# Graph layer: all of Z's products in two parts, sums and small steps moved to ScalarE, GpSimd reordered

## The chip, the core and the metric

One NeuronCore of a Trainium2 chip runs the whole program. The metric is the device time of one execution in microseconds (us). The kernel before was timed three times: median 223.59 us, from 223.0 to 224.91.

The engines are named as the profile names them: PE is TensorE (matrix products and transposes), DVE is VectorE, ACT is ScalarE, POOL is GpSimd, SP is SyncE, which only issues DMAs here.

## What is computed

There are 16 graphs of 512 nodes with 128 features. For a graph with features `x` (512 x 128) and one dense adjacency `A` (512 x 512), seven relations are formed, and the layer takes their maximum, adds a bias and `x` itself, and normalizes each row:

```python
A_list = [A, A, shifted, A.T, A.T, shifted.T, eye]
HW     = x @ W[r, :128] + W_edges[r] @ W[r, 128:]      # per relation r
out    = max over r of (A_list[r] @ HW[r]) + b
y      = x + out
result = (y - mean(y)) / sqrt(var(y) + 1e-5)           # per node, over the features
```

All data are float32. `shifted` is the identity rolled by one row.

## The kernel before

The kernel reorders the products: it first forms Y = A x and Z = A^T x (as 128 x 512 tiles, features on the partitions) and multiplies by the weights afterwards, so the two relations that share an adjacency share its product. The constant part of HW, times the row or column sums of A, is added by short products with 32 rows (`outer_sums`, L728). The three relations without A (`X_RELS`) use x alone.

**Two parts.** To run a float32 product as fast float32r products, an operand v is split: `v_hi` is v rounded to float32r, `v_lo = v - v_hi`. `product` (L669 to L673) then does three products: hi*hi, hi*lo, lo*hi. ScalarE makes the `_hi` tiles (an ACTIVATE with Copy, L302 for `a_hi`, L310 for `at_hi`, whose accumulator also gives the sums of A's rows, followed by a read of the accumulator); GpSimd or VectorE makes the `_lo` tiles by a subtraction of two tiles in SBUF: `a_lo` on GpSimd (L561), `at_lo` of chunks 0 and 1 on VectorE (L436) and of chunks 2 and 3 on GpSimd (L567), `x_lo` on GpSimd (L573).

**Chunks.** A tile of A is four chunks of 128 x 512. Of Z's four chunk products, chunks 1, 2, 3 (`SPLIT_Z`) go in two parts, chunk 0 (`WHOLE_Z`) goes as one float32 product straight from `a` and `xs` (L685). Y uses the transposed chunks `at`, which VectorE makes by 32 x 32 transposes of a second copy of A in blocks (L430).

**The order.** There is no planner: each engine has its queue written out, and semaphores tie them together. For graph g from 1 to 15 (graphs 0 and 1 have shorter ways at the start):

- TensorE: Z's products of g; transposes of x(g+1) (L654); transposes back of the maximum of g-1 (L661); Y's products of chunks 0, 1 (`y_first_split`, which waits for VectorE's `at_lo`); a transpose of the sums (`transpose_sums`, L667, which waits for GpSimd's `sum_parts` and VectorE's `zt_lo`); three relations of x; Y's products of chunks 2, 3; `finish`, with the outer sums and four relations.
- VectorE: transposes of chunks 2, 3 of A(g) (L430); `at_lo` of chunks 0, 1 (L436); `zt_lo` (L446); residual, statistics and means of g-1 (L476, L485, L490); `xt_lo` (L441); two maxima (L460); transposes of chunks 0, 1 of A(g+1); `yt_lo` (L450); four maxima (L463, L467).
- ScalarE: `at_hi` of chunks 2, 3; `zt_hi` (L332); `xt_hi` (L322); `a_hi` of chunk 2 of g+1; `x_hi`; four `sum_rows` (L346) with `best` (L355, relation 0 and its constant) between them; two DMA issues; `a_hi` of chunk 3; `yt_hi` (L337); `at_hi` of chunks 0, 1 of g+1; `a_hi` of chunk 0; the normalized output `o` of g-1 in four pieces (L361); `a_hi` of chunk 1 of g+2.
- GpSimd: `a_lo` of chunk 1 of g+1; the sums (L583 rounds them, L588 and L592 lay out remainder and rounded part); `at_lo` of chunks 2, 3; `x_lo` of g+1; the normalization of g-1 (L604 variance plus epsilon, L606 negated mean, L610 `rstd` by a power, L613 `shift`); `a_lo` of chunks 2, 3 of g+1; `xb` = x + bias of g+1 (L599).
- SP: loads of `a`, blocks and `xs` of g+3, the store of g-1. A buffer of `a` (three of them) was free again when Z's products that read it were done (`z_mm`).

Of the kernel before, what the change touches and what calls it, by code (L numbers as in the profile page):

```python
# [10 lines left out]
F32 = mybir.dt.float32  # L11
F32R = mybir.dt.float32r
ACT = mybir.ActivationFunctionType
ALU = mybir.AluOpType
# [8 lines left out]
Q = 32  # L23


WHOLE_Z, SPLIT_Z = (0,), (1, 2, 3)
SPLIT_Y_VECTOR, SPLIT_Y_GPSIMD = (0, 1), (2, 3)


# [8 lines left out]
def graph_layer(nc, x, adj, W, W_edges, b, tables_d, out):  # L38
# [22 lines left out]
    with ctx:  # L61
# [27 lines left out]
        c_col = sb("c_col", [P, len(X_RELS)])  # L89
        bias = sb("bias", [P, C, OUT])  # L90
        neg_half = sb("neg_half", [P, C])
        zeros = sb("zeros", [P, 2 * C])
        eps = sb("eps", [P, C])

        blocks = ring("blocks", 3, [P, NODES // Q, P])
# [13 lines left out]
        sum_parts = ring("sum_parts", 2, [P, P])  # L109
        o = ring("o", 2, [P, C, OUT])  # L110

        sums_hi = sb("sums_hi", [P, 2 * C], F32R)
        sum_rows = sb("sum_rows", [P, NODES], F32R)
        zt_hi = sb("zt_hi", [P, NODES], F32R)
        zt_lo = sb("zt_lo", [P, NODES], F32R)
# [110 lines left out]
        def _(sp):  # L226
            def load_a(g, halves=(0, 1)):
                for s in a_hi_done:
                    after(sp, s, g - 2)
                after(sp, a_lo_done, len(SPLIT_Z) * (g - 3))  # L230
                after(sp, z_mm, g - 2)
                if g == 3:
                    sp.wait_ge(at0_tr, C)
                for e in halves:
                    sp.dma_start(a[g % 3][e:P:2], adj_d[g][e]).then_inc(a_in[g % 3], 16)
# [6 lines left out]
            def load_x(g, halves=(0, 1)):  # L242
                after(sp, x_lo_done, g - 3)
                after(sp, xt_tr, g - 2)
                after(sp, xb_done, g - 2)
                after(sp, z_mm, g - 2)
                if g in (3, 4):
                    sp.wait_ge(y_mm, g - 2)
                for e in halves:
                    sp.dma_start(xs[g % 3][e:P:2], x_d[g][e]).then_inc(x_in[g % 3], 16)  # L250
# [38 lines left out]
        def _(act):  # L289
# [5 lines left out]
            def split_a(g, j):  # L295
                if g == 0:
                    act.wait_ge(a0_in[j], 16)
                else:
                    act.wait_ge(a_in[g % 3], a_loads(g))
                    after(act, z_mm, g - 1)  # L300
                    after(act, parts_done, 2 * (g - 1))
                act.activation(a_hi[g % 2][:, j, :], a[g % 3][:, j, :], ACT.Copy,  # L302
                               accum_out=sums[g % 2][:, j:j + 1]).then_inc(a_hi_done[j], 1)

            def split_at(g, k):
                act.wait_ge(at_tr, C * (g - 1) + k + 1)
                if k == 0:
                    after(act, y_mm, g - 1)
                    after(act, parts_done, 2 * (g - 1))
                act.activation(at_hi[g % 2][:, k, :], at[g % 2][:, k, :], ACT.Copy,  # L310
                               accum_out=sums[g % 2][:, C + k:C + k + 1]).then_inc(at_hi_done, 1)

# [11 lines left out]
            def round_x(g):  # L324
                act.wait_ge(x_in[g % 3], loads(g, 3, 2))
                after(act, y_mm, g - 1)
                act.activation(x_hi[g % 2][:], xs[g % 3][:], ACT.Copy).then_inc(x_hi_done, 1)

            def split_z(g):
                act.wait_ge(z_mm, g + 1)  # L330
# [40 lines left out]
            for k in range(C):  # L371
                drain_at(k)
            split_xt(0)
            split_z(0)
            act.wait_ge(w_in, 16)
            act.activation(w_hi[:], w[:], ACT.Copy).then_inc(w_hi_done, 1)
# [13 lines left out]
            for g in range(1, GRAPHS):  # L390
                more = g + 1 < GRAPHS
                for k in OWN:
                    split_at(g, k)
                split_z(g)
                if more:
                    split_xt(g + 1)
                    if g == 1:
                        split_a(g + 1, 1)
                    split_a(g + 1, 2)
                    round_x(g + 1)  # L400
                spread_sums(g, (0, 1))
                start_max(g)
                spread_sums(g, (2, 3))
                if g + 2 < GRAPHS:
                    load_blocks(g + 2)
                if more:
                    split_a(g + 1, 3)
                split_y(g)
                if more:
                    for k in AHEAD:  # L410
                        split_at(g + 1, k)
                    split_a(g + 1, 0)
                normalize(g - 1)
                if g + 2 < GRAPHS:
                    split_a(g + 2, 1)
            normalize(GRAPHS - 1, LAST_ON_SCALAR)
            for n, j in enumerate(LAST_ON_SCALAR):
                act.wait_ge(o_done, C * (GRAPHS - 1) + n + 1)
# [3 lines left out]
        def _(dve):  # L422
# [71 lines left out]
            for n in range(2):  # L494
                dve.memset(sum_parts[n][:], 0.0).then_inc(pads_done, 1)
            dve.memset(neg_half[:], -0.5).then_inc(pads_done, 1)
            dve.memset(zeros[:], 0.0).then_inc(pads_done, 1)
            dve.memset(eps[:], EPS).then_inc(pads_done, 1)
            dve.wait_ge(tables_in, 16)
            for n in range(4):  # L500
# [56 lines left out]
        def _(pool):  # L557
# [17 lines left out]

            def split_sums(g):
                n = 2 * C
                for s in a_hi_done:
                    pool.wait_ge(s, g + 1)
                pool.wait_ge(at_hi_done if g else at0_done, C * max(g, 1))  # L580
                after(pool, parts_done, 2 * g)
                after(pool, sums_tr, g - 1)
                pool.tensor_tensor(sums_hi[:], sums[g % 2][:], zeros[:], ALU.add).then_inc(sums_hi_done, 1)  # L583
                pool.wait_ge(sums_hi_done, g + 1)

                parts = sum_parts[g % 2][:].rearrange("p (b a n) -> p b a n", a=2, n=n)
                remainders = sum_parts[g % 2][:].rearrange("p (r b a n) -> p r b a n", r=4, b=2, a=2)[:, :, 0, 1, :]
                pool.tensor_tensor(remainders,  # L588
                                   sums[g % 2][:].rearrange("p (a n) -> p a n", a=1).to_broadcast([P, 4, n]),
                                   sums_hi[:].bitcast(F32).rearrange("p (a n) -> p a n", a=1).to_broadcast([P, 4, n]),  # L590
                                   ALU.subtract).then_inc(parts_done, 1)
                pool.tensor_copy(parts[:, :, 0, :],  # L592
                                 sums_hi[:].bitcast(F32).rearrange("p (a n) -> p a n", a=1).to_broadcast([P, 8, n])
                                 ).then_inc(parts_done, 1)

            def add_bias(g):
                pool.wait_ge(x_in[g % 3], loads(g, 3, 2))
# [1 line left out]
                pool.tensor_tensor(xb[g % 2][:], xs[g % 3][:], (bias if g else xb[0])[:], ALU.add).then_inc(xb_done, 1)  # L599

            def scale_and_shift(g):
                pool.wait_ge(mean_done, C * (g + 1))
                after(pool, rstd_done, g)
                pool.tensor_tensor(var_eps[:], mean_var[:, :, 1], eps[:], ALU.add).then_inc(var_done, 1)  # L604
                after(pool, shift_done, g)
                pool.tensor_tensor(neg_mean[:], zeros[:, 0:C], mean_var[:, :, 0], ALU.subtract  # L606
                                   ).then_inc(neg_mean_done, 1)
                after(pool, o_done, C * g)
                pool.wait_ge(var_done, g + 1)
                pool.tensor_tensor(rstd[:], var_eps[:], neg_half[:], ALU.pow).then_inc(rstd_done, 1)  # L610
                pool.wait_ge(neg_mean_done, g + 1)
                pool.wait_ge(rstd_done, g + 1)
                pool.tensor_tensor(shift[:], neg_mean[:], rstd[:], ALU.mult).then_inc(shift_done, 1)  # L613
# [4 lines left out]
            pool.dma_start(w_edge[:], W[:, FEAT:K_ALL, :].rearrange("r d o -> d r o")).then_inc(edges_in, 16)  # L618
            pool.wait_ge(w_hi_done, 1)
            pool.tensor_tensor(w_lo[:], w[:], w_hi[:].bitcast(F32), ALU.subtract).then_inc(w_lo_done, 1)  # L620
            pool.wait_ge(pads_done, 5)
            split_sums(0)
            split_x(1)
            split_a(1, 1)
            split_a(1, 2)
            split_a(1, 3)
            pool.wait_ge(bias_in, 48)
            add_bias(0)
            add_bias(1)

            for g in range(1, GRAPHS):
                if 1 < g < GRAPHS - 1:
                    split_a(g + 1, 1)
                split_sums(g)
                for k in SPLIT_Y_GPSIMD:
                    split_at(g, k)
                if g == 1:
                    split_a(g + 1, 1)
                if g + 1 < GRAPHS:
                    split_x(g + 1)  # L640
                scale_and_shift(g - 1)
                if g + 1 < GRAPHS:
                    split_a(g + 1, 2)
                    split_a(g + 1, 3)
                    add_bias(g + 1)
            scale_and_shift(GRAPHS - 1)

        @block.tensor
        def _(pe):
# [12 lines left out]
                op.then_inc(back_tr, 1)  # L662

            def transpose_sums(g):
                pe.wait_ge(parts_done, 2 * (g + 1))
                pe.wait_ge(zt_lo_done, g + 1)
                pe.transpose(z_ps[:, 0:P], sum_parts[g % 2][:], ident).then_inc(sums_tr, 1)  # L667

# [9 lines left out]
            def z_products(g):  # L678
                pe.wait_ge(x_lo_done, g)
                pe.wait_ge(sum_rows_done, C * g)  # L680
                for n, j in enumerate(SPLIT_Z):
                    pe.wait_ge(a_lo_done, len(SPLIT_Z) * (g - 1) + n + 1)
                    product(z_ps[:], x_parts(g, j), (a_hi[g % 2][:, j, :], a_lo[g % 2][:, n, :]), n == 0, False)
                for j in WHOLE_Z:
                    op = pe.matmul(z_ps[:], xs[g % 3][:, j, :], a[g % 3][:, j, :], start=False, stop=j == WHOLE_Z[-1])  # L685
                op.then_inc(z_mm, 1)

            def y_whole(g, chunks, stop):
# [126 lines left out]
```

## Time and profile before

| what | us |
|---|---|
| median of three runs | 223.59 |
| lowest and highest run | 223.0, 224.91 |
| the profiled execution, its own time | 221.69 |
| span of its trace, first to last instruction | 219.9 |
| busy: TensorE, VectorE | 205.4, 186.9 |
| busy: GpSimd, ScalarE | 175.2, 171.1 |

The profile comes from one execution. A row of the timeline reads: start in us from the span's start, length in us, engine, line, operation, output<-inputs, shapes, how many were merged (x2), and in brackets the idle time ahead of it with what ended it. A row's length runs from the instruction's start to its end, with any time that it stands still inside; instructions of one engine overlap a little, so the advance of a queue is read from start to start.

### The profile page before, as it was taken

To read this page: it belongs to the slowest core of one execution; us is meant where nothing else is said; L and a number is where in the kernel's file an instruction comes from. 1 tells how busy PE (TensorE), PEld (TensorE's weight loads), DVE (VectorE), ACT (ScalarE), POOL (GpSimd) and SP (SyncE) were. 2 spreads that over 40 slices of the span, in tenths; PEclk is the share of its full clock that TensorE was granted. 3 is DMA by queue.
4 is the path that set the end of the run, shared out by engine and by line. 5 is a ranking of instruction groups with operands and counts; after the bars stand their busy time and mean duration, and the time that the engine had idled before them with its cause. 6 is when DMAs were issued, how large, how long until landed. Compare 5 with 4: busy or idle time off the path is not lost.

```text
span 219.9 us, 3892 instructions
## 1 busy us (share of the span) xinstructions
PE 205.4 (93%) x937; PEld 151.2 (69%) x937; DVE 186.9 (85%) x396; ACT 171.1 (78%) x463; POOL 175.2 (80%) x226
## 2 busy tenths in 40 slices
PE   6698989999999999999999999999999999999940
PEld 2285746777877777777777777777778777777720
DVE  3133779999999999999999999999999999999771
ACT  2485678878989888989889888989899898886601
POOL 3006959999898989898998989898998989896602
PEclk9999999999999999999999999999999999999995
DMA  5999999999799999999799999999899944101011
GB/s 181 283 210 271 319 293 266 257 284 216 214 172 240 217 205 218 190 259 235 229 173 212 222 191 236 199 254 199 230 183 233 225 102 95 51 0 48 1 48 48
DMA packets 59989, 42.37 MB, mean 193 GB/s; under 512 B 2688, under 2 KB 51712, under 8 KB 59968
## 3 DMA queue, kind: packets, MB, share of 16 engines
q1 hardware_dynamic: 42880, 32.71, 65.4%
q10 hardware_dynamic: 16960, 9.18, 22.3%
q0 software_dynamic: 128, 0.26, 0.5%
q8 instruction: 7, 0.11, 0.3%
q14 instruction: 14, 0.11, 0.2%
HBM read 37.94 MB, written 4.19 MB: 192 GB/s over the span
## 4 chain that ended last, share of the span: by engine, by line
PE 80%; DVE 8%; ACT 4%; DMA 3%; issue 2%; SPq 1%; POOL 1%; ACTq 0%; DVEq 0%; POOLq 0%
PE rel_ps L671 11%; PE rel_ps L673 10%; PE rel_ps L672 10%; PE y_ps L671 6%; PE y_ps L673 6%; PE y_ps L672 6%; PE z_ps L685 5%; PE z_ps L672 4%; PE z_ps L673 4%; PE z_ps L671 4%; DMA a<-in_adj_dram 3%; PE back_ps L661 3%; PE rel_ps L728 3%; DVE best L463 3%; PE xt_ps L654 3%
## 5 line engine op out<-in xcount | busy, mean ns | idle before, releaser
L561 POOL TENSOR_TENSOR a_lo<-a,a_hi 128x512 fp32r<-128x512 f32 x45 | 57.6, 1296 | 1.8 <-ACT a_hi L302 1.8
L310 ACT ACTIVATE at_hi<-at 128x512 fp32r<-128x512 f32 x60 | 37.3, 624 | 12.0 <-DVE at L430 12.0
L302 ACT ACTIVATE a_hi<-a 128x512 fp32r<-128x512 f32 x64 | 40.0, 626 | 4.7 <-DMA a<-in_adj_dram 3.9
L430 DVE STREAM_TRANSPOSE at<-blocks 128x512 f32<-128x512 f32 x60 | 39.3, 693 | 0.0
L567 POOL TENSOR_TENSOR at_lo<-at,at_hi 128x512 fp32r<-128x512 f32 x30 | 38.3, 1298 | 0.0
L463 DVE TENSOR_TENSOR best<-rel_ps,best 128x512 f32<-128x512 f32 x48 | 32.9, 686 | 3.3
L361 ACT ACTIVATE o<-t,shift,rstd 128x128 f32<-128x128 f32 x62 | 25.5, 483 | 6.8 <-POOL shift L613 6.8
L460 DVE SCALAR_TENSOR_TENSOR best<-rel_ps,c_col,best 128x512 f32<-128x512 f32 x32 | 24.0, 750 | 5.8 <-PE rel_ps L673 3.7
L671 PE MATMUL y_ps<-at_hi,x_hi 128*128 128x512 f32 x58 | 23.9, 412 | 0.3 <-DVE at_lo L436 0.3
L346 ACT ACTIVATE sum_rows<-z_ps,masks 128x128 fp32r<-128x128 f32 x64 | 20.6, 387 | 2.9 <-PE z_ps L667 2.0
L673 PE MATMUL y_ps<-at_hi,x_lo 128*128 128x512 f32 x58 | 22.7, 392 | 0.0
L672 PE MATMUL y_ps<-at_lo,x_hi 128*128 128x512 f32 x58 | 22.7, 392 | 0.0
L436 DVE TENSOR_TENSOR at_lo<-at,at_hi 128x512 fp32r<-128x512 f32 x28 | 22.6, 847 | 0.0
L337 ACT ACTIVATE yt_hi<-y_ps 128x512 fp32r<-128x512 f32 x16 | 9.6, 599 | 14.9 <-PE y_ps L673 12.6
L671 PE MATMUL rel_ps<-xt_hi,w_hi 128*128 128x512 f32 x48 | 20.7, 431 | 0.0
L599 POOL TENSOR_TENSOR xb<-xs,bias 128x512 f32<-128x512 f32 x15 | 19.5, 1300 | 0.0
L573 POOL TENSOR_TENSOR x_lo<-xs,x_hi 128x512 fp32r<-128x512 f32 x15 | 19.5, 1298 | 0.0
L673 PE MATMUL rel_ps<-xt_hi,w_lo 128*128 128x512 f32 x48 | 19.1, 397 | 0.0
L672 PE MATMUL rel_ps<-xt_lo,w_hi 128*128 128x512 f32 x48 | 18.9, 394 | 0.0
L673 PE MATMUL z_ps<-a_hi,x_lo 128*128 128x512 f32 x45 | 17.8, 396 | 0.0
L672 PE MATMUL z_ps<-a_lo,x_hi 128*128 128x512 f32 x45 | 17.8, 395 | 0.0
L583 POOL TENSOR_TENSOR sums_hi<-sums,zeros 128x8 fp32r<-128x8 f32 x16 | 6.6, 410 | 13.9 <-ACT at_hi L310 13.8
(88 smaller groups left out, 503.0 us busy)
## 6 DMA issues: line engine op xcount, KB each, us to landing
a<-in_adj_dram SPq DMA_DIRECT2D x29, 512.0 KB, 7.2
blocks<-in_adj_dram SPq DMA_DIRECT2D x30, 256.0 KB, 8.8
blocks<-in_adj_dram ACTq DMA_DIRECT2D x30, 256.0 KB, 9.9
xs<-in_x_dram SPq DMA_DIRECT2D x31, 128.0 KB, 9.0
out_dram<-o SPq DMA_DIRECT2D x30, 128.0 KB, 3.8
a<-in_adj_dram ACTq DMA_DIRECT2D x2, 256.0 KB, 5.6
a<-in_adj_dram SPq DMA_DIRECT2D x2, 256.0 KB, 5.7
a<-in_adj_dram ACTq DMA_DIRECT2D x1, 512.0 KB, 9.6
```

The lines of the kernel that those rows point to most:

```text
L302: act.activation(a_hi[g % 2][:, j, :], a[g % 3][:, j, :], ACT.Copy, accum_out=sums[g % 2][:, j:j + 1]).then_inc(a_hi_done[j], 1)
L310: act.activation(at_hi[g % 2][:, k, :], at[g % 2][:, k, :], ACT.Copy, accum_out=sums[g % 2][:, C + k:C + k + 1]).then_inc(at_hi_done, 1)
L361: act.activation(o[g % 2][:, j, :], t[:, j, :], ACT.Identity, bias=shift[:, j:j + 1], scale=rstd[:, j:j + 1]).then_inc(o_done, 1)
L430: dve.transpose(at[g % 2][:, k, :], blocks[g % 3][:].rearrange("p i (h k e) -> p k i h e", k=C, e=2)[:, k]).then_inc(at_tr, 1)
L436: dve.tensor_tensor(at_lo[g % 2][:, k, :], at[g % 2][:, k, :], at_hi[g % 2][:, k, :].bitcast(F32), ALU.subtract).then_inc(at_lo_v, 1)
L460: op = dve.scalar_tensor_tensor(out=best[:], in0=ps, scalar=c_col[:, q:q + 1], in1=best[:], op0=ALU.add, op1=ALU.max)
L463: op = dve.tensor_tensor(best[:], ps, best[:], ALU.max)
L561: pool.tensor_tensor(a_lo[g % 2][:, SPLIT_Z.index(j), :], a[g % 3][:, j, :], a_hi[g % 2][:, j, :].bitcast(F32), ALU.subtract).then_inc(a_l ...
L567: pool.tensor_tensor(at_lo[g % 2][:, k, :], at[g % 2][:, k, :], at_hi[g % 2][:, k, :].bitcast(F32), ALU.subtract).then_inc(at_lo_g, 1)
L671: pe.matmul(ps, wh, vh, start=start, stop=False)
L672: pe.matmul(ps, wh, vl, start=False, stop=False)
L673: return pe.matmul(ps, wl, vh, start=False, stop=stop)
```

## The change

- Chunk 0 of Z goes in two parts too, last of the four. So GpSimd makes a fourth `a_lo` a graph, at the end of its loop, and the float32 product L685 goes.
- The sums: ScalarE rounds them (`round_sums`, behind `zt_hi`), writing the rounded part straight into its eight places; GpSimd makes only the remainder.
- The normalization: ScalarE does variance plus epsilon and the negated mean (`constants`, behind `best`), GpSimd only `rstd` and `shift`.
- GpSimd's order in loop g: `a_lo`(g+1,1), `at_lo`(g,2), the remainder of the sums, `at_lo`(g,3), `x_lo`(g+1), `a_lo`(g+1,2), `rstd` and `shift`, `a_lo`(g+1,3), `xb`(g+1), `a_lo`(g+1,0).
- SP's loads into a buffer of `a` or `xs` no longer wait for `z_mm`, except for graph 3.

```diff
-WHOLE_Z, SPLIT_Z = (0,), (1, 2, 3)
+SPLIT_Z = (1, 2, 3, 0)
...
                 after(sp, a_lo_done, len(SPLIT_Z) * (g - 3))
-                after(sp, z_mm, g - 2)
                 if g == 3:
+                    sp.wait_ge(z_mm, 1)
                     sp.wait_ge(at0_tr, C)
...
+            def round_sums(g):
+                n = 2 * C
+                for s in a_hi_done:
+                    act.wait_ge(s, g + 1)
+                act.wait_ge(at_hi_done if g else at0_done, C * max(g, 1))
+                act.wait_ge(pads_done, 4)
+                after(act, sums_tr, g - 1)
+                after(act, parts_done, g - 1)
+                parts = sum_parts[g % 2][:].bitcast(F32R).rearrange("p (b a n) -> p b a n", a=2, n=n)
+                act.activation(parts[:, :, 0, :], sums[g % 2][:].rearrange("p (a n) -> p a n", a=1).to_broadcast([P, 8, n]),
+                               ACT.Copy).then_inc(sums_hi_done, 1)
+
+            def constants(g):
+                act.wait_ge(mean_done, C * (g + 1))
+                after(act, rstd_done, g)
+                act.activation(var_eps[:], mean_var[:, :, 1], ACT.Identity, bias=eps[:, 0:1]).then_inc(var_done, 1)
+                after(act, shift_done, g)
+                act.activation(neg_mean[:], mean_var[:, :, 0], ACT.Copy, scale=-1.0).then_inc(neg_mean_done, 1)
...
             split_xt(0)
+            round_sums(0)
             split_z(0)
...
                 split_z(g)
+                round_sums(g)
...
                 start_max(g)
+                constants(g - 1)
                 spread_sums(g, (2, 3))
...
+            constants(GRAPHS - 1)
             normalize(GRAPHS - 1, LAST_ON_SCALAR)
...
             def split_sums(g):
                 n = 2 * C
-                for s in a_hi_done:
-                    pool.wait_ge(s, g + 1)
-                pool.wait_ge(at_hi_done if g else at0_done, C * max(g, 1))
-                after(pool, parts_done, 2 * g)
+                pool.wait_ge(sums_hi_done, g + 1)
                 after(pool, sums_tr, g - 1)
-                pool.tensor_tensor(sums_hi[:], sums[g % 2][:], zeros[:], ALU.add).then_inc(sums_hi_done, 1)
...
-                pool.tensor_copy(parts[:, :, 0, :],
...
             def scale_and_shift(g):
-                pool.wait_ge(mean_done, C * (g + 1))
-                after(pool, rstd_done, g)
-                pool.tensor_tensor(var_eps[:], mean_var[:, :, 1], eps[:], ALU.add).then_inc(var_done, 1)
-                after(pool, shift_done, g)
-                pool.tensor_tensor(neg_mean[:], zeros[:, 0:C], mean_var[:, :, 0], ALU.subtract
-                                   ).then_inc(neg_mean_done, 1)
...
             split_a(1, 3)
+            split_a(1, 0)
...
                 if 1 < g < GRAPHS - 1:
                     split_a(g + 1, 1)
+                split_at(g, SPLIT_Y_GPSIMD[0])
                 split_sums(g)
-                for k in SPLIT_Y_GPSIMD:
-                    split_at(g, k)
+                split_at(g, SPLIT_Y_GPSIMD[1])
                 if g == 1:
                     split_a(g + 1, 1)
                 if g + 1 < GRAPHS:
                     split_x(g + 1)
+                    split_a(g + 1, 2)
                 scale_and_shift(g - 1)
                 if g + 1 < GRAPHS:
-                    split_a(g + 1, 2)
                     split_a(g + 1, 3)
                     add_bias(g + 1)
+                    split_a(g + 1, 0)
...
-                    product(z_ps[:], x_parts(g, j), (a_hi[g % 2][:, j, :], a_lo[g % 2][:, n, :]), n == 0, False)
-                for j in WHOLE_Z:
-                    op = pe.matmul(z_ps[:], xs[g % 3][:, j, :], a[g % 3][:, j, :], start=False, stop=j == WHOLE_Z[-1])
+                    op = product(z_ps[:], x_parts(g, j), (a_hi[g % 2][:, j, :], a_lo[g % 2][:, n, :]), n == 0,
+                                 j == SPLIT_Z[-1])
```

## Rows read from the trace of the kernel before

**Rows 1.** The page: busy us, share of the span, instructions.

```profile
PE 205.4 (93%) x937; PEld 151.2 (69%) x937; DVE 186.9 (85%) x396; ACT 171.1 (78%) x463; POOL 175.2 (80%) x226
```

**Rows 2.** Stretches: busy us (count) of PE, PEld, DVE, ACT, POOL; PEclk, DMA share, GB/s.

```profile
101.00:113.20 12.20, 12.20 (x58) 9.27 (x57) 11.73 (x25) 10.65 (x31) 11.26 (x15) 1.00 0.99 215
186.40:198.60 12.20, 12.20 (x59) 9.28 (x58) 11.73 (x25) 10.64 (x30) 11.19 (x15) 1.00 0.08 23
```

**Rows 3.** Waits between 60 and 205 us: total us, times, longest.

```profile
POOL sums_hi L583 <- ACT at_hi L310: 10.6, 12, 2.1
ACT yt_hi L337 <- PE y_ps L673: 9.9, 12, 1.0
```

**Rows 4.** The chain that ended last, at Z's products of graph 7.

```profile
102.57 0.23 PE z_ps L671
...
103.26 0.86 PE z_ps L685 x2
```

**Rows 5.** Timeline of GpSimd over one loop.

```profile
102.59 1.29 POOL L561 TENSOR_TENSOR a_lo<-a,a_hi 128x512 fp32r<-128x512 f32 x1
104.60 0.49 POOL L583 TENSOR_TENSOR sums_hi<-sums,zeros 128x8 fp32r<-128x8 f32 x1 [0.72 <-ACT at_hi L310]
105.17 0.25 POOL L588 TENSOR_TENSOR sum_parts<-sums,sums_hi 128x32 f32<-128x32 f32 x1
...
105.56 2.57 POOL L567 TENSOR_TENSOR at_lo<-at,at_hi 128x512 fp32r<-128x512 f32 x2
...
109.32 0.22 POOL L604 TENSOR_TENSOR var_eps<-mean_var,eps 128x4 f32<-128x4 f32 x1
...
109.68 1.02 POOL L610 TENSOR_TENSOR rstd<-var_eps,neg_half 128x4 f32<-128x4 f32 x1
...
110.99 2.56 POOL L561 TENSOR_TENSOR a_lo<-a,a_hi 128x512 fp32r<-128x512 f32 x2
113.50 1.31 POOL L599 TENSOR_TENSOR xb<-xs,bias 128x512 f32<-128x512 f32 x1
```

**Rows 6.** VectorE, graph 7's pair (first alone, then merged), graph 8's first.

```profile
103.39 1.04 DVE L436 TENSOR_TENSOR at_lo<-at,at_hi 128x512 fp32r<-128x512 f32 x1
...
103.39 1.64 DVE L436 TENSOR_TENSOR at_lo<-at,at_hi 128x512 fp32r<-128x512 f32 x2
...
115.61 0.99 DVE L436 TENSOR_TENSOR at_lo<-at,at_hi 128x512 fp32r<-128x512 f32 x1
```

**Rows 7.** VectorE and GpSimd in graph 15, GpSimd idle until 202.09.

```profile
200.92 0.65 DVE L436 TENSOR_TENSOR at_lo<-at,at_hi 128x512 fp32r<-128x512 f32 x1
...
200.92 1.25 DVE L436 TENSOR_TENSOR at_lo<-at,at_hi 128x512 fp32r<-128x512 f32 x2
...
202.09 0.20 POOL L583 TENSOR_TENSOR sums_hi<-sums,zeros 128x8 fp32r<-128x8 f32 x1 [2.05 <-ACT at_hi L310]
```

**Rows 8.** VectorE's pair (first alone, then merged) and GpSimd in graph 2.

```profile
41.83 1.69 DVE L436 TENSOR_TENSOR at_lo<-at,at_hi 128x512 fp32r<-128x512 f32 x1
...
41.83 2.30 DVE L436 TENSOR_TENSOR at_lo<-at,at_hi 128x512 fp32r<-128x512 f32 x2
...
41.70 1.27 POOL L561 TENSOR_TENSOR a_lo<-a,a_hi 128x512 fp32r<-128x512 f32 x1
43.02 0.56 POOL L583 TENSOR_TENSOR sums_hi<-sums,zeros 128x8 fp32r<-128x8 f32 x1
```

**Rows 9.** ScalarE: accumulator reads that end `a_hi`(8,1) and `at_hi`(7,2).

```profile
102.21 0.19 ACT L302 ACTIVATION_READ_ACCUMULATOR a_hi<-a 128x1 f32 x1
...
103.46 0.19 ACT L310 ACTIVATION_READ_ACCUMULATOR at_hi<-at 128x1 f32 x1
```

**Rows 10.** Groups by line and shape, ScalarE: busy us, mean ns, idle before.

```profile
L346 ACT ACTIVATE sum_rows<-z_ps,masks 128x128 fp32r<-128x128 f32 x64 | 20.6, 387 | 2.9 <-PE z_ps L667 2.0
L302 ACT ACTIVATION_READ_ACCUMULATOR a_hi<-a 128x1 f32 x64 | 12.5, 195 | 0.0
```

**Rows 11.** The chain that ended last, ScalarE in graph 1.

```profile
30.76 0.62 ACT xt_hi L322
```

More of the change, by code:

```diff
@@ L91, in graph_layer @@
         neg_half = sb("neg_half", [P, C])
-        zeros = sb("zeros", [P, 2 * C])
         eps = sb("eps", [P, C])
@@ L110, in graph_layer @@
         o = ring("o", 2, [P, C, OUT])
-        sums_hi = sb("sums_hi", [P, 2 * C], F32R)
         sum_rows = sb("sum_rows", [P, NODES], F32R)
@@ L245, in load_x @@
                 after(sp, xb_done, g - 2)
-                after(sp, z_mm, g - 2)
+                if g == 3:
+                    sp.wait_ge(z_mm, 1)
                 if g in (3, 4):
@@ L300, in split_a @@
                     after(act, z_mm, g - 1)
-                    after(act, parts_done, 2 * (g - 1))
+                    after(act, parts_done, g - 1)
                 act.activation(a_hi[g % 2][:, j, :], a[g % 3][:, j, :], ACT.Copy,
@@ L308, in split_at @@
                     after(act, y_mm, g - 1)
-                    after(act, parts_done, 2 * (g - 1))
+                    after(act, parts_done, g - 1)
                 act.activation(at_hi[g % 2][:, k, :], at[g % 2][:, k, :], ACT.Copy,
@@ L327, in round_x @@
                 act.activation(x_hi[g % 2][:], xs[g % 3][:], ACT.Copy).then_inc(x_hi_done, 1)
+            def round_sums(g):
[5 more added lines that the diff above has]
+                after(act, sums_tr, g - 1)
+                after(act, parts_done, g - 1)
+                parts = sum_parts[g % 2][:].bitcast(F32R).rearrange("p (b a n) -> p b a n", a=2, n=n)
[7 more added lines that the diff above has]
+                act.activation(neg_mean[:], mean_var[:, :, 0], ACT.Copy, scale=-1.0).then_inc(neg_mean_done, 1)
             def split_z(g):
@@ L496, in _ @@
             dve.memset(neg_half[:], -0.5).then_inc(pads_done, 1)
-            dve.memset(zeros[:], 0.0).then_inc(pads_done, 1)
             dve.memset(eps[:], EPS).then_inc(pads_done, 1)
@@ L577, in split_sums @@
                 n = 2 * C
-                for s in a_hi_done:
-                    pool.wait_ge(s, g + 1)
-                pool.wait_ge(at_hi_done if g else at0_done, C * max(g, 1))
-                after(pool, parts_done, 2 * g)
+                pool.wait_ge(sums_hi_done, g + 1)
                 after(pool, sums_tr, g - 1)
-                pool.tensor_tensor(sums_hi[:], sums[g % 2][:], zeros[:], ALU.add).then_inc(sums_hi_done, 1)
-                pool.wait_ge(sums_hi_done, g + 1)
-                parts = sum_parts[g % 2][:].rearrange("p (b a n) -> p b a n", a=2, n=n)
                 remainders = sum_parts[g % 2][:].rearrange("p (r b a n) -> p r b a n", r=4, b=2, a=2)[:, :, 0, 1, :]
@@ L589, in split_sums @@
                                    sums[g % 2][:].rearrange("p (a n) -> p a n", a=1).to_broadcast([P, 4, n]),
-                                   sums_hi[:].bitcast(F32).rearrange("p (a n) -> p a n", a=1).to_broadcast([P, 4, n]),
+                                   sum_parts[g % 2][:, 0:n].rearrange("p (a n) -> p a n", a=1).to_broadcast([P, 4, n]),
                                    ALU.subtract).then_inc(parts_done, 1)
-                pool.tensor_copy(parts[:, :, 0, :],
-                                 sums_hi[:].bitcast(F32).rearrange("p (a n) -> p a n", a=1).to_broadcast([P, 8, n])
-                                 ).then_inc(parts_done, 1)
             def add_bias(g):
@@ L620, in _ @@
             pool.tensor_tensor(w_lo[:], w[:], w_hi[:].bitcast(F32), ALU.subtract).then_inc(w_lo_done, 1)
-            pool.wait_ge(pads_done, 5)
+            pool.wait_ge(pads_done, 4)
             split_sums(0)
@@ L664, in transpose_sums @@
             def transpose_sums(g):
-                pe.wait_ge(parts_done, 2 * (g + 1))
+                pe.wait_ge(parts_done, g + 1)
                 pe.wait_ge(zt_lo_done, g + 1)
```

## The prediction

> **What bounds the kernel now.** I read the busy shares first. TensorE is busy 93% of the span, VectorE 85%, GpSimd 80%, ScalarE 78% [rows 1]: four engines near full, so what matters is how they interlock inside one graph. The stretch table says it more sharply. In a loop of 12.20 us (one graph) TensorE is busy 12.20, VectorE 11.73, ScalarE about 10.6, GpSimd about 11.3, at granted clock 1.00, and the row of the DMA-light stretch at the end of the run is the same, so transfers set nothing [rows 2]. The waits then show who has slack: between 60 and 205 us GpSimd waits once per graph, 10.6 us in twelve waits, for ScalarE's last `at_hi`; ScalarE waits for TensorE's Y product [rows 3]. VectorE has no waits in that list, yet it isn't full by work alone: its first `at_lo` (L436) takes 1.04 or 0.99 us in the loop [rows 6] and 0.65 us where GpSimd is idle [rows 7]. That is a wait inside the instruction, and it decides this change.
>
> **The wait that no list shows.** In the loop GpSimd's `a_lo` runs from 102.59 to 103.88 [rows 5]. VectorE's `at_lo` starts at 103.39 and ends at 104.43, which is 0.55 after the `a_lo` [rows 6]: it stood still until GpSimd let go. For graph 2 the overlap is longer and so is the wait: `a_lo` ends at 42.97, `at_lo`, begun at 41.83, ends at 43.52, again 0.55 later [rows 8]. It works the other way too: `sums_hi` takes 0.20 us alone [rows 7], and 0.49 when it starts at 104.60 beside the second `at_lo`; it ends at 105.09, 0.06 after that `at_lo` (103.39 + 1.64 = 105.03) [rows 5, 6]. A GpSimd operation held up so ends 0.06 - 0.20 plus its own length after the `at_lo`: 1.15 us for a 1.29 us one. So the two engines exclude each other. Before, the loop has a hole for the pair of `at_lo`: GpSimd idles 0.72 us ahead of `sums_hi` [rows 5].
>
> The Trainium skill (SBUF — State Buffer, "Who interferes with whom") says that a VectorE instruction with two SBUF inputs and a GpSimd one that reads SBUF exclude each other whole, and that issue order decides which blocks; the rows show the blocking. By that rule the order would be first `at_lo`, GpSimd's waiting `at_lo`, second `at_lo`: 234.8 as forecast below, where the first rival's order gives 228.4.
>
> **TensorE.** The uncut product of chunk 0 takes 0.86 us in the chain, a product in parts 103.26 - 102.57 = 0.69 [rows 4]. It gains 0.17 a graph: 12.20 becomes 12.03 if TensorE still sets the loop.
>
> **GpSimd.** A large subtraction or sum advances the queue by 2.51 / 2 = 1.255 us (110.99 to 113.50) [rows 5]. Before, seven of them (8.79), the three sums (104.60 to 105.56: 0.96) and the normalization (109.32 to 110.99: 1.67) make 11.42. After: eight (10.04), the remainder alone (0.19 of advance, a row of 0.25), normalization from `rstd` on (109.68 to 110.99: 1.31) make 11.54. This leaves 0.49 in a loop of 12.03, if nobody blocks it. But the new order puts `at_lo`(g,2) ahead of the sums, so the hole is filled: `a_lo`(g+1,1), then at once `at_lo`(g,2), just where VectorE wants its pair. Each `at_lo` slipped in between two large operations costs GpSimd 0.55 + 1.15 - 1.255 = 0.45.
>
> **VectorE, the new bound.** From the end of the pair to the next first `at_lo` VectorE takes 115.61 - 105.03 = 10.58, without idle time [rows 6]. Now the pair, with the port free at its start. The first `at_lo` takes 0.65. GpSimd's `at_lo`(g,2) needs `at_hi`(g,2), whose last part ends at 103.46 + 0.19 = 103.65, only 0.26 after the first `at_lo` begins [rows 9, 6]; so it already waits when the first ends, and goes next: +1.15. The second `at_lo` ends 0.55 after it. Would GpSimd really go before the second `at_lo`? Graph 2 shows one such case: `sums_hi`, waiting since 43.02, ended at 43.58, 0.06 after the first `at_lo`, while the second ended only at 44.13 (41.83 + 2.30) [rows 8]. Loop: 10.58 + 0.65 + 1.15 + 0.55 = 12.93, where the pair alone took 1.25 [rows 7]. On top comes what is left of `a_lo`(g+1,1) when the first `at_lo` wants to start. Its `a_hi` ends at 102.40 [rows 9], 0.99 ahead of the `at_lo`; with 1.30 for the `a_lo` and under 0.1 to start it, the `at_lo` is held up by 0.28. The nearer bound below is 0, since ScalarE gets slack in a longer loop. I take 0.1: 13.03 us a loop. GpSimd with two blocks needs 11.54 + 0.90 = 12.44 and fits; TensorE's 12.03 fits and will wait for the second `at_lo`.
>
> From graph 2's first `at_lo` (41.83) to graph 15's (200.92) lie 13 loops in 159.09 us [rows 7, 8]. 13 x 13.03 = 169.4: +10.3. In graph 15 no `a_lo` is left, but `at_lo`(15,2) still goes between the pair, and the second ends 1.10 late; TensorE needs it only some 2 us after the pair begins, so 0.3 to 1.1 reaches the end, I take 0.6.
>
> **ScalarE.** It gets a 128x64 and two 128x4 copies a graph. Bounds: 0.19 (the 128x1 row) to 0.39 (128x128 out of PSUM) each [rows 10], so 0.6 to 1.2 a graph; I take 0.6, as 64 and 4 columns lie near the short row. They hide under ScalarE's wait for the Y product, 9.9 us in 12 waits [rows 3], and under the slack of a longer loop; without this cover they would cost up to 0.4 a loop, as ScalarE has 12.20 - 10.65 of room. Where `constants` waits for the means, the last two `sum_rows`, two DMA issues, `a_hi` and `yt_hi` stand behind it, but the means are there by then. Only at the start does ScalarE lie on the chain (`xt_hi` of graph 2 at 30.76 [rows 11]): the rounding put in front of it costs 0.19 to 0.39, I take 0.25. The end is even: one small step moves from GpSimd to ScalarE, 0.1 either way.
>
> The Trainium skill (ScalarE: Activation LUTs, "What ACT_TABLE_LOAD costs") gives 186 ns + 0.833 ns a column, 93 more for a pointer operand and 93 of overlap; by that the three would be an estimated 0.43 us a graph, not 0.6, and the sum would stay.
>
> **The queues.** SP's loads of `a` and `x` no longer wait for Z's products but for the four `a_lo`; they start about 1 us earlier, with the stores still ahead of them. No wait of the loop is for a transfer, so this counts nothing. The fourth product of Z waits for GpSimd's last operation; the ring that this closes runs from Z's end over `zt_hi`, the rounding and the remainder, then six large operations and the normalization (7.53 + 1.31), and one product (0.69) back to it: with under 1.5 for ScalarE's two steps and the signals, about 11 us, less than the loop.
>
> **Sum.** 10.3 + 0.6 + 0.25 = 11.2. The profiled execution's own time is 221.69 (span 219.9 and 1.8 around it): 232.9. It lies 1.9 under the median of the runs, 223.59, so 234.8 us is forecast, 5% slower.
>
> **First rival: the pair keeps the port.** If VectorE's second `at_lo` follows the first at once, GpSimd is held 0.55 + 0.60 and its next ends 1.15 later: 2.30 instead of 1.255, 11.54 + 1.05 = 12.59 a loop, GpSimd the bound. 13 x 12.59 is +4.6, with the start +4.8: 221.69 + 4.8 + 1.9 = 228.4. Its floor is GpSimd with two single blocks and VectorE's wait hidden, 12.44: +2.6, with the start 226.5. For it: the two stand side by side in the queue. Against it: graph 2.
>
> **Second rival, the other side: TensorE's loop of 12.03.** 13 x 12.03 = 156.4, -2.7, with the start -2.4: 221.2. It holds if the blocks cost GpSimd less than its 0.49 of room, so under 0.24 for each `at_lo`, for instance because the pair falls into a wait for `at_hi`(g,2). For it: GpSimd's own work fits, and VectorE needs 10.58 + 1.25 = 11.83. Against it: 0.45 for each on the rows, and `at_hi`(g,2) comes 0.26 after the pair begins, so no hole of 1.1 us is there.
>
> **Chances.** Forecast 0.62, first rival 0.22, second 0.16. A measurement of this kernel can tell about 1% from no change. The second rival lies at the edge: 0.09 faster by over 1%, 0.07 within; slower 0.84. The low end takes in the first rival to its floor, 226. The high end has 0.28 for 0.1 (+2.3), the late pair whole (+0.5), the start (+0.15) and the spread of the runs (1 us): 239.
>
> **What would show it.** Right: loops of about 13.0 us; the second `at_lo` of L436 at about 1.7 us, the first at 0.65 to 0.9; GpSimd's `at_lo`(g,2) between them; TensorE waiting for `at_lo` ahead of `y_ps`; Z's four products of 0.69. Wrong: an `at_lo` pair of 1.25 us with GpSimd's operation at 2.3 (first rival), or TensorE without a gap in loops of 12.03 (second). If L436 is not blocked by GpSimd's L567 as it is by L561, the forecast falls.

## The result, and the profile after

The kernel after takes 236.41 us (median of runs from 233.09 to 236.99), 1.050 times the kernel before, with a 95% interval from 1.041 to 1.059. It is slower, by the 5% that was forecast, though the median lies 1.6 us above the 234.8 us named. The ratio compares the faster group of each kernel's runs, here 233.09 and 236.04 of four; the two medians alone give 1.057, and the profiled execution, 236.78, is one of the slower two.

The page of the kernel after, busy times and the chain that ended last by engine, and behind them the same chain of the kernel before:

```profile
PE 210.3 (90%) x952; PEld 154.4 (66%) x952; DVE 198.4 (84%) x395; ACT 181.0 (77%) x511; POOL 190.0 (81%) x177
...
DVE 61%; issue 19%; PE 9%; ACT 3%; DMA 3%; DVEq 1%; POOL 0%; ACTq 0%; SPq 0%; POOLq 0%
...
PE 80%; DVE 8%; ACT 4%; DMA 3%; issue 2%; SPq 1%; POOL 1%; ACTq 0%; DVEq 0%; POOLq 0%
```

TensorE is still the fullest engine, but the chain, which ran through it before, now runs through VectorE. The 19% of "issue" are worth a look: this is time in which an engine waited for nothing that the profile shows. In the chain's loop from graph 7 to graph 8 it comes to 2.83 us, and 0.88 of these stand in the second `at_lo`, where the timeline shows it held up; the rest is in pieces of 0.02 to 0.48 us at VectorE's other instructions, which did not get slower (from the end of a pair to the next one 10.51 us, 10.58 before). VectorE's pair of `at_lo` (L460 now) in graph 7, the first alone and then both merged, the first of graph 8, and the first of graphs 2 and 15:

```profile
111.00 0.77 DVE L460 TENSOR_TENSOR at_lo<-at,at_hi 128x512 fp32r<-128x512 f32 x1
...
111.00 2.47 DVE L460 TENSOR_TENSOR at_lo<-at,at_hi 128x512 fp32r<-128x512 f32 x2
...
123.98 0.82 DVE L460 TENSOR_TENSOR at_lo<-at,at_hi 128x512 fp32r<-128x512 f32 x1
...
45.48 1.26 DVE L460 TENSOR_TENSOR at_lo<-at,at_hi 128x512 fp32r<-128x512 f32 x1
...
215.00 0.65 DVE L460 TENSOR_TENSOR at_lo<-at,at_hi 128x512 fp32r<-128x512 f32 x1
```

The pair took 1.64 us [rows 6] and takes 2.47. The first ends at 111.77, the second at 113.47, 1.70 later. From graph 7 to graph 8 pass 12.98 us; from graph 2 to graph 15 169.52 us, 13.04 a loop, where it was 159.09 [rows 7, 8]. GpSimd over the same loop:

```profile
109.92 1.30 POOL L584 TENSOR_TENSOR a_lo<-a,a_hi 128x512 fp32r<-128x512 f32 x1 [0.51 <-ACT a_hi L302]
111.33 1.59 POOL L590 TENSOR_TENSOR at_lo<-at,at_hi 128x512 fp32r<-128x512 f32 x1
112.89 0.69 POOL L604 TENSOR_TENSOR sum_parts<-sums,sum_parts 128x32 f32<-128x32 f32 x1
113.54 1.29 POOL L590 TENSOR_TENSOR at_lo<-at,at_hi 128x512 fp32r<-128x512 f32 x1
...
117.32 1.01 POOL L617 TENSOR_TENSOR rstd<-var_eps,neg_half 128x4 f32<-128x4 f32 x1
...
118.62 1.31 POOL L584 TENSOR_TENSOR a_lo<-a,a_hi 128x512 fp32r<-128x512 f32 x1
...
122.96 1.30 POOL L584 TENSOR_TENSOR a_lo<-a,a_hi 128x512 fp32r<-128x512 f32 x1 [0.54 <-ACT a_hi L302]
```

Read the ends in turn: GpSimd's `a_lo` at 111.22; VectorE's first `at_lo` at 111.77, 0.55 later; GpSimd's `at_lo`, begun at 111.33 but held up, at 112.92, 1.15 later; VectorE's second at 113.47, 0.55 later; the remainder of the sums, begun at 112.89, at 113.58, 0.11 after it, with 0.69 us instead of 0.25 [rows 5]. They take turns, one at a time. The hole of 0.72 us [rows 5] is now a wait of 0.51 for `a_hi`, one operation too early to be of use.

TensorE in the loop, in its waits between 60 and 215 us (total, times, longest), and at Y's second product and Z's last:

```profile
PEld y_ps L680 <- DVE at_lo L460: 11.0, 12, 1.0
...
PE y_ps L680 <- DVE at_lo L460: 5.8, 12, 0.5
POOL a_lo L584 <- ACT a_hi L302: 5.6, 11, 0.5
```

```profile
113.52 0.50 PE L680 MATMUL y_ps<-at_hi,x_hi 128*128 128x512 f32 x1 [0.48 <-DVE at_lo L460]
...
123.61 0.39 PE L680 MATMUL z_ps<-a_hi,x_hi 128*128 128x512 f32 x1
...
124.30 0.60 PE L663 MATMUL xt_ps<-tables,xs 128*128 128x128 f32 x4
```

Chunk 0 of Z now takes 124.30 - 123.61 = 0.69 us for 0.86 [rows 4]. TensorE gained that and waits 0.48 a loop for the second `at_lo`; in the stretch table it is busy 12.35 us of 13.00:

```profile
111.00:124.00 13.00, 12.35 (x60) 9.43 (x59) 12.53 (x26) 11.15 (x33) 12.21 (x12) 1.00 1.14 205
```

**Where the time came from.** The span grew from 219.9 to 234.8, by 14.9 us: 3.65 up to graph 2's first `at_lo` (41.83 to 45.48), 10.43 in the 13 loops, 0.82 from graph 15's first `at_lo` to the end (18.98 to 19.80). Of the first part 3.43 arose before anything that the change touches, at Z's product of graph 0, which ended at 11.18 before and at 14.61 after. In the kernel before, and in the kernel after:

```profile
6.24 1.96 PE L758 MATMUL z_ps<-a,xs 128*128 128x512 f32 x4 [1.00 <-DMA a<-in_adj_dram]
9.20 1.98 PE L758 MATMUL z_ps<-a,xs 128*128 128x512 f32 x4 [1.01 <-DMA a<-in_adj_dram]
```

```profile
8.19 6.42 PE L766 MATMUL z_ps<-a,xs 128*128 128x512 f32 x8 [2.95 <-DMA a<-in_adj_dram]
```

The first chunk of A landed 2 us later, and the eight records took 6.42 us. Both kernels issue the same loads in the same order there. In the five experiments below, whose start is the same up to there, this product ended between 11.13 and 13.96 us; the 11.13 is that of the kernel after with one move inside the loop (`sums_first`):

```profile
9.15 1.98 PE L766 MATMUL z_ps<-a,xs 128*128 128x512 f32 x4 [1.24 <-DMA a<-in_adj_dram]
```

So these 3.4 us are the start's own spread and not the change's. The change's share of this execution is 11.5 us.

### The profile page after: what moved, and what is told of

It is laid out like the page before. It is cut to its first block, busy times and chain, and to the rows that moved or that the text cites. A ratio compares the mean times of both kernels' runs of the same rounds, so it can differ in the third digit from the quotient of the medians.

```text
span 234.8 us, 3940 instructions
## 1 busy us (share of the span) xinstructions
PE 210.3 (90%) x952; PEld 154.4 (66%) x952; DVE 198.4 (84%) x395; ACT 181.0 (77%) x511; POOL 190.0 (81%) x177
## 4 chain that ended last, share of the span: by engine, by line
DVE 61%; issue 19%; PE 9%; ACT 3%; DMA 3%; DVEq 1%; POOL 0%; ACTq 0%; SPq 0%; POOLq 0%
DVE best L487 14%; DVE at L454 13%; DVE at_lo L460 8%; DVE stats L509 5%; DVE best L484 5%; DVE yt_lo L474 4%; DVE zt_lo L470 4%; DVE t L500 4%; DMA a<-in_adj_dram 3%; PE z_ps L766 3%; DVE mean_var L514 2%; PE y_ps L700 2%; DVE best_by_chunk L491 1%; ACT a_hi L302 1%; DVEq L209 1%
## 5 line engine op out<-in xcount | busy, mean ns | idle before, releaser
L584 POOL TENSOR_TENSOR a_lo<-a,a_hi 128x512 fp32r<-128x512 f32 x60 | 77.8, 1300 | 8.2 <-ACT a_hi L302 8.2
L590 POOL TENSOR_TENSOR at_lo<-at,at_hi 128x512 fp32r<-128x512 f32 x30 | 43.2, 1440 | 3.4 <-ACT at_hi L310 2.5
L460 DVE TENSOR_TENSOR at_lo<-at,at_hi 128x512 fp32r<-128x512 f32 x28 | 35.1, 1292 | 0.0
L680 PE MATMUL y_ps<-at_hi,x_hi 128*128 128x512 f32 x58 | 25.4, 438 | 7.2 <-DVE at_lo L460 7.1
L617 POOL TENSOR_TENSOR rstd<-var_eps,neg_half 128x4 f32<-128x4 f32 x16 | 16.2, 1015 | 9.5 <-ACT var_eps L345 9.5
L682 PE MATMUL z_ps<-a_hi,x_lo 128*128 128x512 f32 x60 | 23.5, 392 | 0.0
L680 PE MATMUL z_ps<-a_hi,x_hi 128*128 128x512 f32 x60 | 23.5, 392 | 0.0
L681 PE MATMUL z_ps<-a_lo,x_hi 128*128 128x512 f32 x60 | 23.4, 390 | 0.0
L680 PEld LDWEIGHTS y_ps<-at_hi,x_hi 128*128 128x128 f32 x58 | 10.9, 188 | 14.9 <-DVE at_lo L460 13.2
```

Source lines behind the costliest of these rows:

```text
L460: dve.tensor_tensor(at_lo[g % 2][:, k, :], at[g % 2][:, k, :], at_hi[g % 2][:, k, :].bitcast(F32), ALU.subtract).then_inc(at_lo_v, 1)
L584: pool.tensor_tensor(a_lo[g % 2][:, SPLIT_Z.index(j), :], a[g % 3][:, j, :], a_hi[g % 2][:, j, :].bitcast(F32), ALU.subtract).then_inc(a_l ...
L590: pool.tensor_tensor(at_lo[g % 2][:, k, :], at[g % 2][:, k, :], at_hi[g % 2][:, k, :].bitcast(F32), ALU.subtract).then_inc(at_lo_g, 1)
L680: pe.matmul(ps, wh, vh, start=start, stop=False)
L681: pe.matmul(ps, wh, vl, start=False, stop=False)
L682: return pe.matmul(ps, wl, vh, start=False, stop=stop)
```

## The experiments

The theory: VectorE's pair of `at_lo` and GpSimd's large operations shut each other out, and the new order puts GpSimd's `at_lo`(g,2) between the two of the pair. The rivals: GpSimd's eighth large operation, or ScalarE's new steps, are the load that sets 13.0.

### The remainder ahead of GpSimd's first at_lo (ratio 1.027)

```diff
-                split_at(g, SPLIT_Y_GPSIMD[0])
                 split_sums(g)
+                split_at(g, SPLIT_Y_GPSIMD[0])
                 split_at(g, SPLIT_Y_GPSIMD[1])
```

> The kernel after with one move: GpSimd makes the remainder of the sums ahead of its first at_lo, as before. The work of every engine is that of the kernel after. Theory (VectorE's pair of at_lo and GpSimd's at_lo of chunk 2 shut each other out): GpSimd waits again for the rounded sums where VectorE wants its pair, the pair runs as one, its second at_lo falls from 1.7 to 0.7 us, and GpSimd alone sets the loop: 11.54 + 0.55 + 0.60 + 1.15 - 1.255 = 12.6 us, some 229 us in all. Rival (the work itself, GpSimd's eighth large operation or ScalarE's three steps, sets 13.0): the loop stays 13.0, 235 us or more.

Measured: 1.027 of the kernel before, interval 1.018 to 1.036. GpSimd, then VectorE's pair merged, and the first of the pair in two loops:

```profile
104.30 2.56 POOL L584 TENSOR_TENSOR a_lo<-a,a_hi 128x512 fp32r<-128x512 f32 x2
107.49 0.64 POOL L604 TENSOR_TENSOR sum_parts<-sums,sum_parts 128x32 f32<-128x32 f32 x1 [0.63 <-ACT sum_parts L339]
```

```profile
105.90 2.12 DVE L460 TENSOR_TENSOR at_lo<-at,at_hi 128x512 fp32r<-128x512 f32 x2
...
105.90 1.51 DVE L460 TENSOR_TENSOR at_lo<-at,at_hi 128x512 fp32r<-128x512 f32 x1
...
118.53 1.51 DVE L460 TENSOR_TENSOR at_lo<-at,at_hi 128x512 fp32r<-128x512 f32 x1
```

The pair runs as one: the first `at_lo` ends at 107.41, 0.55 after the second `a_lo` (106.86), the second at 108.02, 0.61 later. The loop is 12.63, where the theory put 12.6. So the same work in another order gives back 0.4 us a loop; a load that sets 13.0 would not. This is the first rival of the prediction, met here as an order of its own: its price of 12.59 was right, its place was not in the kernel after.

### The kernel before with GpSimd's at_lo ahead of the sums (ratio 1.042)

```diff
-                split_sums(g)
-                for k in SPLIT_Y_GPSIMD:
-                    split_at(g, k)
+                split_at(g, SPLIT_Y_GPSIMD[0])
+                split_sums(g)
+                split_at(g, SPLIT_Y_GPSIMD[1])
```

> The kernel before with one move: GpSimd's at_lo of chunk 2 ahead of the sums, nothing else of the change. Theory: the mutual blocking alone makes the loss, so the second at_lo of VectorE takes about 1.7 us and the loop about 13.0 us, 233 to 236 us. Rival (the fourth a_lo on GpSimd, or ScalarE's steps, make the loss): the loop stays at 12.2 us, 223.6 us.

Measured: 1.042, interval 1.033 to 1.052. VectorE's pair (first alone, then merged, then the first of the next graph) and GpSimd:

```profile
111.17 0.77 DVE L436 TENSOR_TENSOR at_lo<-at,at_hi 128x512 fp32r<-128x512 f32 x1
...
111.17 2.46 DVE L436 TENSOR_TENSOR at_lo<-at,at_hi 128x512 fp32r<-128x512 f32 x2
...
124.20 0.78 DVE L436 TENSOR_TENSOR at_lo<-at,at_hi 128x512 fp32r<-128x512 f32 x1
```

```profile
110.10 1.30 POOL L561 TENSOR_TENSOR a_lo<-a,a_hi 128x512 fp32r<-128x512 f32 x1 [0.94 <-ACT a_hi L302]
111.50 1.59 POOL L567 TENSOR_TENSOR at_lo<-at,at_hi 128x512 fp32r<-128x512 f32 x1
113.05 0.65 POOL L583 TENSOR_TENSOR sums_hi<-sums,zeros 128x8 fp32r<-128x8 f32 x1
```

A loop of 13.03, with seven large operations on GpSimd and nothing new on ScalarE; GpSimd even idles 0.94 us a loop. The pair and its neighbour look just as in the kernel after. This one move is enough for the whole loss, and the fourth `a_lo` adds nothing to it in this order. It is not free in every order: with the sums first, the loop is 12.63 us with the fourth `a_lo` (the experiment above) and 12.20 without it (the one below).

### ScalarE's steps alone (ratio 0.997)

The kernel before with `round_sums` and `constants` on ScalarE; Z's chunk 0 whole, GpSimd's order as before.

```diff
+                round_sums(g)
...
+                constants(g - 1)
...
+                pool.wait_ge(sums_hi_done, g + 1)
...
-                pool.tensor_tensor(sums_hi[:], sums[g % 2][:], zeros[:], ALU.add).then_inc(sums_hi_done, 1)
```

> The kernel before with the sums' rounding and the two small steps moved to ScalarE; Z's chunk 0 whole as before, GpSimd's order as before. Theory: no loss, TensorE sets the loop at 12.2 us, 223 to 224 us. Rival (ScalarE's steps cost, through what queues behind them): a loop of more than 12.2, up to 13.0, 226 us or more.

Measured: 0.997, interval 0.992 to 1.002: no difference. The first of VectorE's pair in two loops:

```profile
106.11 0.94 DVE L458 TENSOR_TENSOR at_lo<-at,at_hi 128x512 fp32r<-128x512 f32 x1
...
118.31 0.95 DVE L458 TENSOR_TENSOR at_lo<-at,at_hi 128x512 fp32r<-128x512 f32 x1
```

The loop is 12.20, as before. ScalarE's steps are hidden, and GpSimd's time that they free is not on the path.

### The kernel after with one SBUF input for the pair (ratio 0.986)

VectorE's two `at_lo` subtract a PSUM bank that stands still at that point, not `at_hi`. What Y's chunks 0 and 1 compute is changed by it; the number, length and order of the instructions are not.

```diff
-                dve.tensor_tensor(at_lo[g % 2][:, k, :], at[g % 2][:, k, :], at_hi[g % 2][:, k, :].bitcast(F32),
+                dve.tensor_tensor(at_lo[g % 2][:, k, :], at[g % 2][:, k, :], rel_ps[3][:],
                                   ALU.subtract).then_inc(at_lo_v, 1)
```

> The kernel after, with VectorE's two at_lo subtracting a PSUM bank instead of at_hi, so that they have one input in SBUF and not two; this changes what Y's first two chunks compute. Work, order and waits stay. Theory: without the second SBUF input the pair isn't blocked, each at_lo takes about 0.68 us, TensorE sets the loop at 12.03 to 12.1 us, 221 to 222 us plus what the start adds. Rival (order, work or waits of the change set 13.0, not the blocking): the loop stays 13.0, 235 us.

Measured: 0.986, interval 0.980 to 0.992. VectorE's pair in two loops, and GpSimd beside the first:

```profile
104.61 1.26 DVE L460 TENSOR_TENSOR at_lo<-at,rel_ps 128x512 fp32r<-128x512 f32 x2
...
116.59 1.25 DVE L460 TENSOR_TENSOR at_lo<-at,rel_ps 128x512 fp32r<-128x512 f32 x2
```

```profile
102.31 2.60 POOL L584 TENSOR_TENSOR a_lo<-a,a_hi 128x512 fp32r<-128x512 f32 x2
104.93 1.29 POOL L590 TENSOR_TENSOR at_lo<-at,at_hi 128x512 fp32r<-128x512 f32 x1
```

The pair takes 1.26 us although GpSimd's `a_lo` ends only at 104.91 and its `at_lo` starts at once and takes its 1.29. The loop is 11.98 here, TensorE's own pace: in the stretch table it is busy 12.00 us of 12.00. With all else of the change in place, the second SBUF input alone makes the difference between 12.0 and 13.0 us. The Trainium skill (SBUF — State Buffer, "Who interferes with whom") states this rule, that a VectorE instruction with at most one SBUF input, outside its two-port modes, does not contend with GpSimd; here the trace agrees: 1.26 us for two.

### rstd beside the pair (ratio 0.993)

If a large operation of GpSimd must not stand there, one that reads little may: `rstd` reads 128x4. `rstd` and `shift` of a graph are done one loop later, between `a_lo`(g+1,1) and the remainder; `t` gets a second buffer, and `o` is made and stored one loop later.

```diff
                     split_a(g + 1, 1)
-                split_at(g, SPLIT_Y_GPSIMD[0])
+                if g > 1:
+                    scale_and_shift(g - 2)
                 split_sums(g)
+                split_at(g, SPLIT_Y_GPSIMD[0])
                 split_at(g, SPLIT_Y_GPSIMD[1])
...
-                scale_and_shift(g - 1)
...
-        t = sb("t", [P, C, OUT])
+        t = ring("t", 2, [P, C, OUT])
...
-                if g > 0:
-                    store(g - 1)
+                if g > 1:
+                    store(g - 2)
```

> The kernel after, with rstd and shift of a graph done one loop later, on GpSimd between a_lo of chunk 1 and the remainder of the sums, the place where VectorE wants its pair; t gets a second buffer, o is made and stored one loop later. Same results, same work. Theory: the pair and rstd's 1.02 us run side by side if rstd holds no SBUF port while it computes; then VectorE's second at_lo is back at 0.7 us, only the rest of a_lo is waited for (0.3), and TensorE sets a loop of 12.05 to 12.2: 221 to 223.5 us, 1.5% to 0 faster than before. If rstd holds the port for its whole length, the first at_lo takes 1.9 us or more and the loop is 12.5 or longer, 228 us. Rival to the theory (the eighth large operation is too much for GpSimd in any order): 12.5 or longer, without a long at_lo.

Measured: 0.993, interval 0.988 to 0.998: less than 1% below the kernel before, and well below the kernel after. GpSimd, then VectorE's pair (first alone, merged, first of the next graph):

```profile
103.44 2.58 POOL L590 TENSOR_TENSOR a_lo<-a,a_hi 128x512 fp32r<-128x512 f32 x2
105.96 1.49 POOL L623 TENSOR_TENSOR rstd<-var_eps,neg_half 128x4 f32<-128x4 f32 x1
107.59 0.20 POOL L626 TENSOR_TENSOR shift<-neg_mean,rstd 128x4 f32<-128x4 f32 x1
107.74 0.25 POOL L610 TENSOR_TENSOR sum_parts<-sums,sum_parts 128x32 f32<-128x32 f32 x1
```

```profile
105.70 0.86 DVE L466 TENSOR_TENSOR at_lo<-at,at_hi 128x512 fp32r<-128x512 f32 x1
...
105.70 1.47 DVE L466 TENSOR_TENSOR at_lo<-at,at_hi 128x512 fp32r<-128x512 f32 x2
...
117.70 0.89 DVE L466 TENSOR_TENSOR at_lo<-at,at_hi 128x512 fp32r<-128x512 f32 x1
```

`rstd` waits for the first `at_lo` (1.49 instead of 1.02 us), and the second runs beside it without delay: it ends 0.61 after the first. The loop is 12.00, with the same eight large operations; so in this order they are not too many for GpSimd.

## Why the prediction was right, and where its sizes were off

- **What bounds the loop.** It said VectorE, through the pair, at 13.03 us a loop: 13.04 measured over the 13 loops. The first of these is 13.47 long, the others 12.96 to 13.04, so that the mean agrees to 0.01 is in part luck. Its terms are in the ends read above: 10.51 from pair to pair (123.98 - 113.47), 0.77, 1.15 and 0.55 make 12.98, for 10.58, 0.75, 1.15 and 0.55. It called the 10.58 "without idle time"; the stretch tables show VectorE idle for 0.47 us of a loop, before [rows 2] and after, in short gaps that the longer loop did not close.
- **Who goes first.** The choice between forecast and first rival hung on one case, graph 2 [rows 8]. In the kernel after GpSimd's waiting operation goes ahead of VectorE's second `at_lo` in every pair from graph 2 to graph 15: the second ends 1.69 to 1.71 us after the first.
- **The rest of `a_lo`.** 0.1 was taken between 0 and 0.28; from graph 3 to graph 14 the first `at_lo` takes 0.76 to 0.82 against 0.65 alone, so 0.11 to 0.17.
- **GpSimd and TensorE.** That both fit was right: GpSimd waits 0.5 a loop for `a_hi`, TensorE 0.48 for the second `at_lo`.
- **The second rival**, a loop of TensorE's 12.03, needed a hole for the pair. With the blocking taken out, or `rstd` put there, this loop appears (11.98 and 12.00): its price was right too, its condition failed as the rows had said.
- **ScalarE.** Three steps were taken at 0.6 us, the lower bound. The groups of the kernel after, by line and shape:

```profile
L345 ACT ACTIVATE var_eps<-mean_var,eps 128x4 f32<-128x4 f32 x16 | 4.8, 299 | 5.1 <-DVE mean_var L514 5.1
L339 ACT ACTIVATE sum_parts<-sums 128x64 fp32r<-128x64 f32 x16 | 3.9, 246 | 0.2
...
L347 ACT ACTIVATE neg_mean<-mean_var 128x4 f32<-128x4 f32 x16 | 3.0, 190 | 0.0
```

  Their lengths sum to 0.735 us; of ScalarE's queue, read from start to start in graph 7, they take 0.20, 0.14 and 0.10, or 0.44. For the three lengths the estimates from the Trainium skill (ScalarE: Activation LUTs, "What ACT_TABLE_LOAD costs") are 282, 239 and 189 ns, near 299, 246 and 190. Nothing hung on the size: the steps are hidden, as `scalar_only` shows. That they would cost up to 0.4 a loop uncovered doesn't follow from its rows: the room of 12.20 - 10.65 = 1.55 is more than the 1.2 of its upper bound.
- **The ends.** The start was put at 0.25, for the rounding alone, and is 0.22 without the late first load; the rounding takes 0.15 of it, from its start at 34.28 to that of `xt_hi` at 34.43. The end was put at 0.6, between 0.3 and 1.1, and is 0.82; the kernel before with GpSimd's `at_lo` ahead of the sums shows nearly the same (235.0 - 215.22 = 19.8 for 18.98), and `sums_first`, whose last pair runs as one, does not (225.8 - 206.85 = 19.0), so it is the late pair of graph 15.
- **The sum** for the profiled execution was 232.9 and that execution took 236.78. The missing 3.9 us are 3.4 of late start, which no term of the sum foresaw, 0.2 at the end, 0.1 in the loops, and 0.2 in what lies around the span (2.0 for 1.8). The forecast of 234.8 came nearer to the median than this by chance: it added 1.9 because the profiled execution before lay so far under the median of its runs, while the one after lies 0.4 above. The spread of the runs had been read from three runs, 223.0 to 224.91, and is wider: the four after go from 233.09 to 236.99.

## What to carry to other kernels

Before moving work on GpSimd, look at what VectorE does at that moment: an instruction with two SBUF inputs and a large GpSimd operation excluded each other wherever they met here, and no list of waits names it; only an instruction that is longer than the same one elsewhere does. An idle gap on GpSimd can be the only place where VectorE gets through, so filling it can cost more than it frees; fill it with work that reads little of SBUF, as `rstd` does. Of the orders tried, turn by turn was the dearest for two short instructions between long ones (13.0 us a loop, 12.6 with the pair kept together), so keep such a pair together or give it a single SBUF input (12.0).

## What the runs showed of the hardware that was not expected

Not every operation of GpSimd blocks VectorE for its whole length. The power behind `rstd`, 1.02 us long on 128x4, waited for the first `at_lo` but let the second, with two SBUF inputs, pass beside it (its end 0.61 us after the first, for 0.60 with GpSimd idle [rows 7]), while a subtraction on 512 columns holds it up: a waiting `at_lo`, 0.65 us alone, ends 0.55 after it. That only the reads of `rstd` block would explain this, but no run here separates its reads from its computing. And the start of the program is a source of spread of its own: Z's first product, the same in all these kernels, ended at 11.18 us in the kernel before and at 14.61 in the kernel after, and this difference is about a third of the effect under study.
